# One broadcast copy for two, and two subtractions from GpSimd to VectorE, in a fused transformer kernel

## The chip, the core and the metric

The kernel runs on one core of a Trainium2 chip. The core has TensorE (PE, matmuls into PSUM), VectorE (DVE), ScalarE (ACT), GpSimd (POOL) and SyncE (SP, which here only starts DMAs). Each engine takes its own instructions strictly in their order; they wait for one another through semaphores. The metric is the device time of one execution in microseconds (us), the median of several runs.

## The reference

Two transformer layers, in fp32, over 1024 tokens of width 512, each of the four parts followed by a residual sum and a layer norm. The change touches the first part alone, attention with a latent key and value space and 32 heads:

```python
c_q = hidden_states @ w_q_down                       # 1024 x 192
q_nope = (c_q @ w_q_up_nope)...                      # per head 128
q_rope = _apply_rope((c_q @ w_q_up_rope)...)         # per head 64
c_kv = hidden_states @ w_kv_down                     # 1024 x 64
k_rope = _apply_rope(hidden_states @ w_k_rope)
q_lat = einsum('bhsd,hdr->bhsr', q_nope, wuk)
scores = (q_lat @ c_kv^T + q_rope @ k_rope^T) / sqrt(192), causal
probs = softmax(scores)
out_lat = probs @ c_kv                               # per head 64
out = (out_lat @ wuv^T per head) @ w_out
```

The other parts are a linear layer with a routed low-rank addition, an attention with ALiBi bias, and a gated feed-forward part.

## The kernel before, in words

An fp32 matrix is fed to PE as a sum of two fp32r parts: `h`, a rounded copy (made on ACT), and `l`, the rest (x minus h). A product is then three matmuls (h h, h l, l h; helper `three`, L78). So each q needs a copy `q_h` and a subtraction `q_l`.

`stage_mla` works through the 32 heads in 16 pairs, one round of a loop for each. Round 0 and round 15 are written out, rounds 1 to 14 run in a loop. A round has 16 steps n = 0 to 15: step n is the query tile n // 2 (128 rows) of head n % 2 of the pair. In every step PE computes the scores against the keys up to the diagonal (`score`, ended by the mask matmul of L457), DVE takes the row maximum (`row_max`, L664), ACT the exponential (`exp`, L592), and two steps later PE transposes the result block by block into the two PSUM buffers `tb` (`turn`, L471), from where ACT copies blocks 0 to 3 (L600) and DVE blocks 4 to 7 (L672). The scores of step n go to one of two PSUM tiles `sc`, so `score(n)` waits for `exp(n - 2)`; `turn(n)` waits for `exp(n)` and for each `tb` buffer until the copy of the step before has read it, first `tb0` (ACT's copy), after four blocks `tb1` (DVE's copy).

What else belongs to a pair is spread over the steps by tables, one for each engine: `WORK` (PE), `ACT_WORK`, `DVE_WORK`, `POOL_WORK`, `SP_WORK`. In step n an engine does its score work first, then the entries of its table for n, in their order. The order is fixed by the tables; nothing is scheduled. The entries that matter here:

- `latent`: PE forms the next pair's weights in PSUM bank `mb0` (L421, L422), ACT copies and splits them.
- `query`: PE forms the next pair's q (steps 5 to 9), ACT scales it into `q_f`, `rope` on POOL rotates half of it (with `r_sw`, swapped by small DMAs).
- `split_query`: ACT rounds `q_f` into `q_h` (L585), then POOL subtracts to get `q_l` (L735), 128 x 1024 for each head of the next pair.
- `invert`, `sums`: DVE inverts the sums of the softmax, PE transposes them into `mb0` (L480), DVE copies the 2 rows to `rT` (L643), and SP starts the broadcast `rb<-rT` (L364): row e of `rT` to the 64 partitions of head e. Group g = 0 (queries 0 to 511) is done in step 9, group 1 in step 1 of the next round.
- `values`: PE multiplies the turned probabilities with c_kv (L495). When `rb` is there, DVE multiplies the result by it (`ol_f`, L651): group 0 in step 12, group 1 in step 4 of the next round. ACT rounds (`split_out`, L579), POOL subtracts (`lower_out`, L717).
- `out_weights`, `out`: PE forms wuv times w_out and then the pair's share of the output, which DVE adds to `x_tok` (L659).

The banks `mb0` and `mb1` are shared by all these; a matmul waits until the earlier contents of its bank have been read (`bank_free`).

Of the kernel before, what the change touches and what calls it, by code (L numbers as in the profile page):

```python
# [16 lines left out]
F32 = mybir.dt.float32  # L17
# [3 lines left out]
ALU = mybir.AluOpType  # L21
# [7 lines left out]
BANK = 512  # L29
# [39 lines left out]
def from_one(eng, sem, value):  # L69

    if not (isinstance(value, int) and value <= 0):
        eng.wait_ge(sem, value)
# [177 lines left out]
def stage_mla(nc, io, keep):  # L250

    with ExitStack() as ctx:
# [6 lines left out]
        q_f = [al.sb(f"q_f{e}", [P, S]) for e in range(2)]  # L259
        r_f, r_sw = al.sb("r_f", [P, S]), al.sb("r_sw", [P, S])  # L260
        q_h = [[al.sb(f"q_h{u}{e}", [P, S], F32R) for e in range(2)] for u in range(2)]
# [28 lines left out]

        QUERIES = [(1, 0), (1, 1), (0, 0), (0, 1)]

        WORK = {0: [("out", 0)], 1: [("out", 1), ("sums", 1)], 2: [("values", 1), ("latent", 0)],
                3: [("values", 2), ("out", 2)], 4: [("out", 3), ("values", 3)], 5: [("query", 0)], 6: [("query", 1)],
                7: [("out", 4), ("out", 5)], 8: [("query", 2)], 9: [("query", 3), ("sums", 0)], 10: [("out", 6), ("out", 7)],
                11: [("out_weights", 0)], 12: [("values", 0)]}
        ACT_WORK = {2: [("latent", 0)], 5: [("split_out", 1), ("query", 0)], 6: [("query", 1)], 8: [("query", 2)],
                    9: [("query", 3)], 11: [("split_query", 0), ("out_weights", 0)], 12: [("split_query", 1)],
                    13: [("split_out", 0)]}
        DVE_WORK = {0: [("invert", 1), ("out", 0)], 1: [("out", 1), ("sums", 1)], 3: [("out", 2)],  # L300
                    4: [("out", 3), ("values", 3)], 7: [("out", 4), ("out", 5)], 8: [("invert", 0)],
                    9: [("sums", 0)], 10: [("out", 6), ("out", 7)], 11: [("out_weights", 0)], 12: [("values", 0)]}
        POOL_WORK = [("lower_weights", 0), ("lower_out", 1), ("rope", 0), ("rope", 1),
                     ("split_query", 0), ("split_query", 1), ("lower_out", 0)]
        SP_WORK = [("sums", 1), ("load_q", 0), ("rope", 0), ("rope", 1), ("sums", 0), ("load_o", 0)]

        OUT_BANK = (0, 1, 0, 0, 0, 1, 0, 1)
# [3 lines left out]
        def pair_of(kind, k):  # L311

            if kind in ("latent", "query", "split_query", "lower_weights", "rope", "load_q"):
                return 1
            late = kind == "out" or (kind == "values" and k > 0) or (kind in ("sums", "invert", "split_out", "lower_out") and k == 1)
            return -1 if late else 0
# [38 lines left out]
        with nc.Block() as block:  # L355

            @block.sync
            def _(sp):
                def sums(rnd, p, g):

                    sp.wait_ge(mb_read[0], reads(rnd, "sums", g))
                    half = slice(g * BANK, (g + 1) * BANK)
                    for e in range(2):
                        sp.dma_start(rb[64 * e:64 * e + 64, half],  # L364
                                     rT[e:e + 1, half].unsqueeze(1).to_broadcast([1, 64, BANK])).then_inc(rb_in[g], 16)

                def load_q(rnd, r, k):

# [265 lines left out]
            def _(dve):  # L634
# [4 lines left out]

                def sums(rnd, p, g):  # L640
                    dve.wait_ge(turned_ok, 2 * p + g + 1)
                    from_one(dve, rb_in[g], 32 * p)
                    dve.tensor_copy(rT[:, g * BANK:(g + 1) * BANK], mb[0][0:2, :]).then_inc(mb_read[0], 1)  # L643

                def values(rnd, p, k):
                    g = 0 if k == 0 else 1
                    dve.wait_ge(pv, 2 * p + g + 1)
                    dve.wait_ge(rb_in[g], 32 * (p + 1))
                    from_one(dve, olat_l, 2 * p + g - 1)
                    half = slice(g * BANK, (g + 1) * BANK)  # L650
                    dve.tensor_tensor(ol_f[:, half], mb[g][:], rb[:, half], ALU.mult).then_inc(mb_read[g], 1)  # L651
# [5 lines left out]
                def out(rnd, p, j):  # L657
                    dve.wait_ge(op, 8 * p + j + 1)
                    dve.tensor_tensor(keep.x[:, j, :], mb[OUT_BANK[j]][:], keep.x[:, j, :],  # L659
                                      ALU.add).then_inc(mb_read[OUT_BANK[j]], 1)  # L660

                def row_max(p, n):
                    dve.wait_ge(scores, NS * p + n + 1)
# [12 lines left out]

                def run(rnd, n, u):
                    for kind, k in works(DVE_WORK, rnd, n):
                        work[kind](rnd, rnd + pair_of(kind, k), k)

                def steps(rnd, u):
                    for n in range(NS):
# [20 lines left out]
            def _(pool):  # L703
# [25 lines left out]
                    pool.tensor_tensor(q_f[1][0:64, half], r_f[0:64, half], r_sw[0:64, half], ALU.add).then_inc(qadd, 1)  # L729
                    pool.wait_ge(qadd, 4 * r + 2 * k + 2)  # L730

                def split_query(r, e, u):

                    pool.wait_ge(qh_ok, 2 * r + e + 1)
                    pool.tensor_tensor(q_l[1 - u][e][:], q_f[e][:], q_h[1 - u][e][:].bitcast(F32), ALU.subtract).then_inc(ql_ok, 1)  # L735
                    pool.wait_ge(ql_ok, 2 * r + e + 1)

                work = {"lower_weights": lower_weights, "lower_out": lower_out, "rope": rope}

                def steps(rnd, u):  # L740
                    for kind, k in works({0: POOL_WORK}, rnd, 0):
                        if kind == "split_query":
                            split_query(rnd + 1, k, u)
                        else:
                            work[kind](rnd, rnd + pair_of(kind, k), k)

                rounds(pool, lambda: steps(-1, 1), steps, lambda: steps(PAIRS, 0))

# [1187 lines left out]
```

## Time and profile before

| | |
|---|---|
| median of 3 runs | 1740.96 us (1740.73 to 1741.52) |
| profiled execution, its own time | 1741.52 us |
| its span, first to last instruction | 1739.7 us |
| busy in the span: PE, DVE, ACT, POOL | 1520.0, 965.3, 770.1, 474.2 us |
| `stage_mla` in the span | about 46 to 826 us |
| granted TensorE clock, mean | 0.924 |

Times inside the span are us from its first instruction. A row of a timeline gives start, duration, engine, line, operation, output and inputs, shapes and count; in brackets how long the engine had been idle and what released it. Instructions of one engine overlap a little: the next one starts some 0.1 us before the end shown of the one ahead, so that what an instruction adds to a full engine is the distance from its start to the next start. Of matmuls the ends are modelled, the starts are not.

The rounds of `stage_mla` are alike: the multiplications by `rb` of group 0 start at 105.15, 151.19, 197.41, ... 750.07 us, 46.0 to 46.2 us apart. The round looked at below is the one whose step 13 lies at 335 us.

### The profile page before, as it was taken

What the parts mean: (1) busy time and instruction counts of PE and PEld (TensorE: products, weight loads), DVE (VectorE), ACT (ScalarE), POOL (GpSimd) and SP (SyncE); (2) the same over time, 40 slices, a digit from 0 to 9 for tenths busy, and PEclk for the clock granted to TensorE, in tenths of its full rate; (3) what the DMA queues carried; (4) which work ended last, traced back from release to release, by engine and by line L of the source; (5) the groups of instructions that cost most, each with busy time, mean ns of one, the idle gap of its engine ahead of it and who ended that gap; (6) DMA issues with size and microseconds to landing.
All of it is one profiled execution on the core that took longest, in us unless ns stands there. A gap on an engine that the chain in (4) does not pass through costs nothing. (4 is left out here: it accounts for less than half of the span.)

```text
span 1739.7 us, 25899 instructions
## 1 busy us (share of the span) xinstructions
PE 1520.0 (87%) x9096; PEld 1052.3 (60%) x9096; DVE 965.3 (55%) x1373; ACT 770.1 (44%) x1679; POOL 474.2 (27%) x389
## 2 busy tenths in 40 slices
PE   6599999999999999997689537898998878998994
PEld 4466677776676777664468424444554466776773
DVE  3145555554454555454556937566672265777775
ACT  2365666666556555653211012565665425223221
POOL 0444444444443433320200520000100002443441
PEclk9699999999999999999689856899997799999997
DMA  3244444444444444443300082333350320000001
GB/s 110 56 44 47 38 44 44 44 46 46 46 46 34 43 44 44 36 26 13 133 5 1 0 113 34 50 50 50 59 121 2 120 87 0 0 0 1 0 0 49
DMA packets 58553, 75.18 MB, mean 43 GB/s; under 512 B 19636, under 2 KB 33076, under 8 KB 57976
## 3 DMA queue, kind: packets, MB, share of 16 engines
q1 hardware_dynamic: 57320, 69.91, 29.1%
q0 software_dynamic: 1168, 4.39, 1.9%
q8 instruction: 42, 0.69, 0.2%
q14 instruction: 23, 0.19, 0.0%
HBM read 41.69 MB, written 2.10 MB: 25 GB/s over the span
## 5 line engine op out<-in xcount | busy, mean ns | idle before, releaser
L664 DVE TENSOR_REDUCE nmax<-sc 128x1 f32<-128x128 f32 (+7 forms) x256 | 192.5, 752 | 180.5 <-PE sc L457 180.5
L1368 ACT ACTIVATE l_probs<-l_banks 128x512 f32<-128x512 f32 (+3 forms) x384 | 165.8, 495 | 156.6 <-PE l_banks L1311 120.1
L1397 DVE TENSOR_REDUCE pm<-l_sm 128x2 f32<-128x1024 f32 (+1 forms) x192 | 175.8, 955 | 89.8 <-PE l_sm L1282 48.5
L600 ACT COPY pt<-tb 128x512 f32<-128x512 f32 (+3 forms) x256 | 129.3, 505 | 200.9 <-PE tb L471 198.1
L592 ACT ACTIVATE probs<-sc,nmax 128x128 f32<-128x128 f32 (+7 forms) x256 | 190.6, 744 | 60.7 <-DVE nmax L664 60.5
L471 PE MATMUL tb<-ident,probs 128*128 128x128 f32 x1152 | 175.8, 277 | 2.2 <-ACT pt L600 1.1
L78 PE MATMUL sc<-k_h,q_h 128*128 128x512 f32 (+3 forms) x384 | 144.9, 377 | 22.3 <-POOL q_l L735 14.6
L1282 PE MATMUL l_sm<-kT,qT 64*128 64x512 f32 (+3 forms) x384 | 111.6, 458 | 44.6 <-DMA kT<-gated_early 21.4
L1307 PE MATMUL l_banks<-qT,kT 64*128 64x512 f32 (+3 forms) x384 | 137.2, 461 | 14.5 <-DMA qT<-mT 11.3
L495 PE MATMUL mb<-pt,ckv 128*64 128x512 f32 (+3 forms) x768 | 137.7, 494 | 0.1
L78 PE MATMUL sc<-k_h,q_l 128*128 128x512 f32 (+3 forms) x384 | 133.8, 348 | 0.0
L78 PE MATMUL sc<-k_l,q_h 128*128 128x512 f32 (+3 forms) x384 | 133.6, 348 | 0.0
L471 PEld LDWEIGHTS tb<-ident,probs 128*128 128x128 f32 x1152 | 123.3, 141 | 9.7 <-DVE pt L672 5.6
L659 DVE TENSOR_TENSOR x_tok<-mb,x_tok 128x512 f32<-128x512 f32 x128 | 88.1, 689 | 64.1 <-PE mb L78 62.5
L1307 PEld LDWEIGHTS l_banks<-qT,kT 64*128 64x128 f32 x384 | 63.9, 202 | 90.7 <-ACT l_probs L1368 58.0
L78 PEld LDWEIGHTS sc<-k_h,q_h 128*128 128x128 f32 x384 | 72.9, 190 | 58.7 <-issue 34.8
L1779 ACT CAST a_h<-act_f 128x512 fp32r<-128x512 f32 x28 | 17.4, 621 | 181.3 <-DVE act_f L1831 181.3
L717 POOL TENSOR_TENSOR ol_l<-ol_f,ol_h 128x512 fp32r<-128x512 f32 x32 | 41.3, 1291 | 197.8 <-ACT ol_h L579 197.8
L1826 DVE RECIPROCAL den<-den 128x512 f32<-128x512 f32 x28 | 93.9, 3353 | 1.0
L1282 PEld LDWEIGHTS l_sm<-kT,qT 64*128 64x128 f32 x384 | 55.3, 208 | 61.3 <-DVE pm L1397 28.8
L735 POOL TENSOR_TENSOR q_l<-q_f,q_h 128x1024 fp32r<-128x1024 f32 x32 | 75.9, 2372 | 49.8 <-ACT q_h L585 49.7
L495 PEld LDWEIGHTS mb<-pt,ckv 128*64 128x64 f32 x768 | 49.7, 136 | 65.6 <-issue 57.4
(293 smaller groups left out, 3324.4 us busy)
## 6 DMA issues: line engine op xcount, KB each, us to landing
wout<-in_w_out SPq DMA_DIRECT2D x16, 512.0 KB, 7.2
r_sw<-r_f SPq DMA_DIRECT2D x128, 64.0 KB, 2.0
rb<-rT SPq DMA_DIRECT2D x64, 128.0 KB, 9.0
qT<-gated_early SPq DMA_DIRECT2D x96, 64.0 KB, 3.5
nope_t<-in_nope_by_dim SPq DMA_DIRECT2D x16, 192.0 KB, 5.7
gated_early<-in_L_attn_w_qkv SPq DMA_DIRECT2D x1, 3072.0 KB, 15.7
kT<-gated_early SPq DMA_DIRECT2D x48, 64.0 KB, 2.8
kT<-stage SPq DMA_DIRECT2D x48, 64.0 KB, 2.4
```

What stands on the lines that cost most here:

```text
L78: last = pe.matmul(out, l, r, start=start and n == 0, stop=stop and n == len(terms) - 1)
L471: last = pe.transpose(tb[TB[g]][:, b, :], probs[n % 4][:, (j0 + b) * P:(j0 + b + 1) * P], keep.ident[:])
L495: last = pe.matmul(mb[g][64 * e:64 * e + 64, off:BANK], keep.ckv[:, j, :], pt[g][:, e, j, off:BANK], start=(j == 0), stop=(j == 4 * g + 3))
L592: act.activation(probs[s][:, 0:w], sc[n % 2][:, 0:w], ACT.Exp, bias=nmax[:, s:s + 1], accum_out=ssum[:, n:n + 1]).then_inc(exped, 1)
L600: act.copy(pt[i // 4][:, e, j0:j0 + nb, (i % 4) * P:(i % 4 + 1) * P], tb[TB[g]][:, 0:nb, :]).then_inc(pt_act, 1)
L659: dve.tensor_tensor(keep.x[:, j, :], mb[OUT_BANK[j]][:], keep.x[:, j, :], ALU.add).then_inc(mb_read[OUT_BANK[j]], 1)
L664: dve.tensor_reduce(nmax[:, n % 4:n % 4 + 1], sc[n % 2][:, 0:(n // 2 + 1) * P], AX.X, ALU.max, negate=True).then_inc(negmax, 1)
L1282: last = pe.matmul(dst[:, par, 0:w], qT[b][r, s, i * P:(i + 1) * P], kT[b][r, s, c0:c0 + w], start=True, stop=not diagonal)
L1307: last = pe.matmul(banks[:, at, 0:w], kT[b][r, h // 2, j * P:(j + 1) * P], qT[b][r, h // 2, q0:q0 + w], start=True, stop=not diagonal)
L1368: act.activation(probs[(NC * g + c) % RING][:, h, 0:w], banks[:, (E_STEPS * g + n) % SLOTS, 0:w], ACT.Exp).then_inc(exped, 1)
L1397: dve.tensor_reduce(pm[g % 2][:, 2 * s:2 * s + 2, i, half], slot(("m", g, n))[:, :, 0:w], AX.X, ALU.max, negate=True).then_inc(freed, 1)
L1826: dve.reciprocal(den[:], den[:]).then_inc(rec_ok, 1)
```

## The change

Four edits:

1. `rb<-rT` is one DMA with all 128 partitions as its destination (source 2 rows, each read 64 times), in place of two DMAs with 64. The semaphore counts go from 32 to 16 a pair.
2. The two subtractions `q_l` go from POOL (L735) to DVE, to steps 13 and 14.
3. On ACT the rounding `q_h` moves from steps 11 and 12 to 12 and 13, in step 13 behind `split_out`.
4. On PE in step 2, `latent` stands ahead of `values(1)`.

```diff
-        WORK = {0: [("out", 0)], 1: [("out", 1), ("sums", 1)], 2: [("values", 1), ("latent", 0)],
+        WORK = {0: [("out", 0)], 1: [("out", 1), ("sums", 1)], 2: [("latent", 0), ("values", 1)],
...
-                    9: [("query", 3)], 11: [("split_query", 0), ("out_weights", 0)], 12: [("split_query", 1)],
-                    13: [("split_out", 0)]}
+                    9: [("query", 3)], 11: [("out_weights", 0)], 12: [("split_query", 0)],
+                    13: [("split_out", 0), ("split_query", 1)]}
...
-                    9: [("sums", 0)], 10: [("out", 6), ("out", 7)], 11: [("out_weights", 0)], 12: [("values", 0)]}
-        POOL_WORK = [("lower_weights", 0), ("lower_out", 1), ("rope", 0), ("rope", 1),
-                     ("split_query", 0), ("split_query", 1), ("lower_out", 0)]
+                    9: [("sums", 0)], 10: [("out", 6), ("out", 7)], 11: [("out_weights", 0)], 12: [("values", 0)],
+                    13: [("split_query", 0)], 14: [("split_query", 1)]}
+        POOL_WORK = [("lower_weights", 0), ("lower_out", 1), ("rope", 0), ("rope", 1), ("lower_out", 0)]
...
-                    for e in range(2):
-                        sp.dma_start(rb[64 * e:64 * e + 64, half],
-                                     rT[e:e + 1, half].unsqueeze(1).to_broadcast([1, 64, BANK])).then_inc(rb_in[g], 16)
+                    sp.dma_start(rb[:, half], rT[:, half].unsqueeze(1).to_broadcast([2, 64, BANK])).then_inc(rb_in[g], 16)
...
-                    dve.wait_ge(rb_in[g], 32 * (p + 1))
+                    dve.wait_ge(rb_in[g], 16 * (p + 1))
...
+                def split_query(r, e, u):
+
+                    dve.wait_ge(qh_ok, 2 * r + e + 1)
+                    dve.tensor_tensor(q_l[1 - u][e][:], q_f[e][:], q_h[1 - u][e][:].bitcast(F32), ALU.subtract).then_inc(ql_ok, 1)
...
-                def split_query(r, e, u):
-
-                    pool.wait_ge(qh_ok, 2 * r + e + 1)
-                    pool.tensor_tensor(q_l[1 - u][e][:], q_f[e][:], q_h[1 - u][e][:].bitcast(F32), ALU.subtract).then_inc(ql_ok, 1)
-                    pool.wait_ge(ql_ok, 2 * r + e + 1)
```

The order on VectorE at the end of a round, steps 12 to 15 of round 0 (all rounds but the last have it), before:

```order
L655 TENSOR_TENSOR wo_l<-mb,wo_h 128x512
L664 TENSOR_REDUCE nmax<-sc 128x1
L672 COPY pt<-tb 128x2x128
L651 TENSOR_TENSOR ol_f<-mb,rb 128x512
L664 TENSOR_REDUCE nmax<-sc 128x1
L672 COPY pt<-tb 128x2x128
L664 TENSOR_REDUCE nmax<-sc 128x1
L672 COPY pt<-tb 128x3x128
L664 TENSOR_REDUCE nmax<-sc 128x1
L672 COPY pt<-tb 128x3x128
```

The same place of the changed kernel (where lines have moved by three):

```order
L653 TENSOR_TENSOR wo_l<-mb,wo_h 128x512
L667 TENSOR_REDUCE nmax<-sc 128x1
L675 COPY pt<-tb 128x2x128
L649 TENSOR_TENSOR ol_f<-mb,rb 128x512
L667 TENSOR_REDUCE nmax<-sc 128x1
L675 COPY pt<-tb 128x2x128
L663 TENSOR_TENSOR q_l<-q_f,q_h 128x1024
L667 TENSOR_REDUCE nmax<-sc 128x1
L675 COPY pt<-tb 128x3x128
L663 TENSOR_TENSOR q_l<-q_f,q_h 128x1024
L667 TENSOR_REDUCE nmax<-sc 128x1
L675 COPY pt<-tb 128x3x128
```

The two subtractions now stand ahead of the row maxima of steps 14 and 15, and the second also ahead of the last copy of `turn(13)`.

The order on PE in step 2 of the loop's rounds, before (`sc` are scores, the rows of `nope_t` are `latent`, those of `pt` are `values(1)`):

```order
L480 MATMUL mb<-ident,rinv 2x128 x4
L72 REGISTER_ALU
L78 MATMUL sc<-k_h,q_h 128x256
L78 MATMUL sc<-k_l,q_h 128x256
L78 MATMUL sc<-k_h,q_l 128x256
L457 MATMUL sc<-mask,ident_b 128x128
L471 MATMUL tb<-ident,probs 128x128
L72 REGISTER_ALU
L495 MATMUL mb<-pt,ckv 64x512 x4
L418 ISA
L72 REGISTER_ALU
L421 MATMUL mb<-wuk,nope_t 128x64
```

And of the changed kernel:

```order
L455 MATMUL sc<-mask,ident_b 128x128
L469 MATMUL tb<-ident,probs 128x128
L416 ISA
L72 REGISTER_ALU
L419 MATMUL mb<-wuk,nope_t 128x64
L420 MATMUL mb<-wuk,nope_t 64x64
L419 MATMUL mb<-wuk,nope_t 128x64
L420 MATMUL mb<-wuk,nope_t 64x64
L72 REGISTER_ALU
L493 MATMUL mb<-pt,ckv 64x512 x4
```

`latent` writes bank `mb0`, which the transposed sums of L480 still fill until DVE's copy to `rT` has read them; `values(1)` writes `mb1`.

## Rows read from the trace of the kernel before

**Rows 1.** Windows: busy us of PE, PEld, DVE, ACT, POOL; clock, DMA share, GB/s.
```profile
315.00:360.00 45.00, 44.69 (x270) 31.36 (x268) 23.17 (x39) 26.60 (x62) 18.23 (x14) 1.00 0.48 44
...
72.00:82.00 10.00, 8.29 (x35) 7.03 (x35) 1.99 (x5) 4.25 (x16) 3.99 (x4) 0.50 0.00 1
```

**Rows 2.** Timeline of PE at a round's end; columns: start, duration, then what.
```profile
334.93 0.23 PE L457 MATMUL sc<-mask,ident_b 128*128 128x128 bf16 x1
...
338.44 0.50 PE L78 MATMUL sc<-k_h,q_h 128*128 128x512 f32 x1 [0.25 <-ACT probs L592]
...
341.38 1.23 PE L471 MATMUL tb<-ident,probs 128*128 128x128 f32 x8
342.36 0.48 PE L78 MATMUL mb<-wo_h,ol_h 128*128 128x512 f32 x1
```

**Rows 3.** Timeline of DVE in the same stretch.
```profile
335.57 0.69 DVE L651 TENSOR_TENSOR ol_f<-mb,rb 128x512 f32<-128x512 f32 x1 [2.44 <-DMA rb<-rT]
336.18 1.08 DVE L664 TENSOR_REDUCE nmax<-sc 128x1 f32<-128x896 f32 x1
...
337.50 1.22 DVE L664 TENSOR_REDUCE nmax<-sc 128x1 f32<-128x1024 f32 x1
338.64 0.55 DVE L672 COPY pt<-tb 128x384 f32<-128x384 f32 x1
340.20 1.22 DVE L664 TENSOR_REDUCE nmax<-sc 128x1 f32<-128x1024 f32 x1 [1.02 <-PE sc L457]
341.35 0.55 DVE L672 COPY pt<-tb 128x384 f32<-128x384 f32 x1
```

**Rows 4.** Timeline of ACT in the same stretch.
```profile
333.83 1.03 ACT L585 CAST q_h<-q_f 128x1024 fp32r<-128x1024 f32 x1
...
338.80 0.59 ACT L600 COPY pt<-tb 128x512 f32<-128x512 f32 x1
339.28 1.13 ACT L592 ACTIVATE probs<-sc,nmax 128x1024 f32<-128x1024 f32 x1
```

**Rows 5.** The page's group of `q_l` on POOL.
```profile
L735 POOL TENSOR_TENSOR q_l<-q_f,q_h 128x1024 fp32r<-128x1024 f32 x32 | 75.9, 2372 | 49.8 <-ACT q_h L585 49.7
```

**Rows 6.** Tile `k_l`: durations in ns, least, median, most.
```profile
L246 DVE TENSOR_TENSOR k_l<-k_f,k_h x2: 673/674/675, 36.8 to 45.0; 128x512 fp32r<-128x512 f32 x2
```

**Rows 7.** Timeline of SP: the issues of group 0.
```profile
324.19 1.15 SPq L364 DMA_DIRECT2D rb<-rT  x2
```

**Rows 8.** DMA from 326 to 329 us, `rb` alone: packets, MB, share of 16 engines.
```profile
q1 hardware_dynamic: 41, 0.08, 93.1%
```

**Rows 9.** DMA from 316 to 317.5 us, `r_sw` alone (32 partitions to 32).
```profile
DMA packets 120, 0.18 MB, mean 118 GB/s; under 512 B 34, under 2 KB 34, under 8 KB 120
...
q1 hardware_dynamic: 120, 0.18, 48.2%
```

**Rows 10.** DMA from 335.2 to 336.5 us, mostly `wout` from HBM.
```profile
DMA packets 267, 0.44 MB, mean 342 GB/s; under 512 B 55, under 2 KB 55, under 8 KB 267
```

**Rows 11.** Timeline of all engines in step 2 of the next round.
```profile
345.88 0.67 DVE L643 COPY rT<-mb 2x512 f32<-2x512 f32 x1
...
345.94 0.28 PE L471 MATMUL tb<-ident,probs 128*128 128x128 f32 x1
...
346.15 1.94 PE L495 MATMUL mb<-pt,ckv 128*64 128x512 f32 x8
```

**Rows 12.** Timeline ahead of the first pair's scores.
```profile
68.67 1.99 ACT L585 CAST q_h<-q_f 128x1024 fp32r<-128x1024 f32 x2 [9.58 <-POOL q_f L729]
69.85 4.76 POOL L735 TENSOR_TENSOR q_l<-q_f,q_h 128x1024 fp32r<-128x1024 f32 x2 [1.27 <-ACT q_h L585]
...
72.34 0.45 PE L78 MATMUL sc<-k_h,q_h 128*128 128x128 f32 x1 [14.56 <-POOL q_l L735]
```

**Rows 13.** Timeline in the last round, step 6, and behind it.
```profile
774.28 0.50 PE L78 MATMUL sc<-k_h,q_h 128*128 128x512 f32 x1 [1.99 <-ACT probs L592]
...
817.52 0.69 DVE L651 TENSOR_TENSOR ol_f<-mb,rb 128x512 f32<-128x512 f32 x1 [4.90 <-DMA rb<-rT]
```

More of the change, by code:

```diff
@@ L641, in sums @@
                     dve.wait_ge(turned_ok, 2 * p + g + 1)
-                    from_one(dve, rb_in[g], 32 * p)
+                    from_one(dve, rb_in[g], 16 * p)
                     dve.tensor_copy(rT[:, g * BANK:(g + 1) * BANK], mb[0][0:2, :]).then_inc(mb_read[0], 1)
@@ L678, in run @@
                     for kind, k in works(DVE_WORK, rnd, n):
-                        work[kind](rnd, rnd + pair_of(kind, k), k)
+                        if kind == "split_query":
+                            split_query(rnd + 1, k, u)
+                        else:
+                            work[kind](rnd, rnd + pair_of(kind, k), k)
                 def steps(rnd, u):
@@ L741, in steps @@
                     for kind, k in works({0: POOL_WORK}, rnd, 0):
[L742 to L745, printed above, removed]
+                        work[kind](rnd, rnd + pair_of(kind, k), k)
                 rounds(pool, lambda: steps(-1, 1), steps, lambda: steps(PAIRS, 0))
```

## The prediction, made before the changed kernel ran

> **What bounds the kernel now.** I read the windows first. In a 45 us piece of the attention loop PE is busy for 44.7 us at full clock, DVE for 23, ACT for 27, POOL for 18 [rows 1]. So PE sets the pace there, and work moved between the others is worth something only where PE waits. The timelines then show where that is: at the round's end, in a chain that alternates between DVE, ACT and PE. It is the same in all rounds: they start 46.0 to 46.2 us apart.
>
> The chain begins with DVE in step 12, which multiplies by `rb` and has waited 2.44 us for that DMA [rows 3]. Behind it, in order, stand the row maxima of steps 13 (336.18) and 14 (337.50), though the scores of step 13 were done at about 335.2 (mask matmul 334.93 [rows 2]; in step 15 a maximum starts 0.26 us after such a row). PE's score(15) waits for exp(13) until 338.44 [rows 2]. DVE takes the maximum of step 15 at 340.20, after 1.02 us idle, and the copy out of `tb1` of turn(13) from 341.35 to 341.90 [rows 3]. turn(14) on PE starts at 341.38, stops after four blocks for that copy, and only 0.46 us after its end, at 342.36, the next matmuls, out(0), start [rows 2]. From there PE runs full again. So what delays DVE's last copy delays PE by as much, once a round.
>
> **The subtractions on DVE.** On POOL one takes 2.37 us [rows 5]. DVE's time for it does not stand in the trace. The nearest row is the same operation with half the columns, 674 ns [rows 6]. A row maximum of 896 columns takes 1.08 and of 1024 takes 1.22 [rows 3], about 1.05 to 1.1 ns a column, so 1024 columns take about 1.22 us, of which some 0.09 overlap with the next instruction: 1.13 us each. The bounds are 1.0 (a slope of 0.9) and 1.35 (twice the half). I walk DVE through the round with rb unchanged: the first stands where the maximum of step 14 began, 337.50 to 338.63. Its `q_h` is ready: it takes the place of ACT's copy that now starts at 333.83 [rows 4]. Maximum 14 to 339.77 (1.14 as now), copy to 340.23 (0.46 as now), second subtraction to 341.36. Its `q_h` on ACT follows `split_out`, where now the copy of 338.80 starts [rows 4], and ends near 339.84, in time. Maximum 15 starts at 341.36 where it now starts at 340.20. That is 2.26 us of new work less 1.10 us of slack: 1.16 us late. `tb1` is free at 343.06, and out(0) starts 1.16 us later. ACT's own path is later too: its extra copy (1.03 less the overlap of 0.09) puts exp(14) at 340.23 instead of 339.28 [rows 4] and the `tb0` copy's end near 341.9, so turn(14) could start near 342.0; that is before 343.1, so it hides behind DVE. POOL's `lower_out` is over at 340.3 and out of the way.
>
> Price: 15 rounds (the last has no next pair) x (1.16 - e), where e is how much earlier `rb` lands, since the whole chain hangs on it. e counts up to 0.99: then the maximum of step 13 waits for its scores (336.18 - 335.19).
>
> **The one DMA.** Two issues start at 324.19 [rows 7]. While they run, 41 packets of 2 KB in 3 us keep 16 engines 93% busy: 1.09 us a packet on an engine, 28 GB/s together [rows 8]. So all engines queue for one source, 68 ns a packet. Before `rb`, small DMAs with 32 source partitions show 86 such packets in 1.5 us at 48% (with the 34 tiny ones counted as nothing): at most 135 ns each [rows 9]. From HBM to all partitions it is 342 GB/s, 21 an engine, under 96 ns [rows 10]. 128 packets at 68 ns are 8.7 us, whichever engines carry them. By this the merged DMA gains the late second issue and the ragged start and end of 16 queues. Of the 11.4 us from the first issue to DVE's start (324.19 to 335.57), 2.7 are not data; I give e = 0.5, and bounds of 0.99 (all that counts) and -0.5 (a slower start).
>
> The Trainium skill, DMA: Bandwidth & Descriptors, "Why a DMA increments its semaphore by 16 and not by 1", says that a DMA runs on the largest number up to 16 that divides both patterns' slowest dimension, which for a source of 2 rows is two engines. No row here shows such a DMA. By the sum above it would take 64 packets x 135 ns = 8.6 us, so e stays at about 0.5; rival C below is what could go wrong with few engines.
>
> **latent ahead of values(1).** PE ends turn(0) at 346.15 and now goes on with values(1) in `mb1`. `latent` needs `mb0`, which DVE reads (to `rT`) from 345.88 to 346.55 [rows 11]. PE would wait until 346.60: 0.45 us, and nothing stands behind it that could fill in. Both pieces have the same length in either order, and what gets earlier by it (ACT's split of the weights, the loads of SP) is not waited for by a full PE. It needs both pieces in one round: rounds 1 to 14, 14 x 0.45 = 6.3 us. Bounds: 0.2 if DVE's copy comes a little sooner relative to PE, 0.7.
>
> **Start.** Ahead of the first pair PE waits 14.56 us, at last for `q_l` [rows 12]. POOL starts the first at 69.85 and two take 4.76. On DVE the first ends at 71.0 instead of 72.2 and the second near 72.1 instead of 74.6. Step 0 starts 1.3 us earlier; step 2, which follows step 1 at once, 2.4 to 2.6 earlier. PE has half its clock there (0.50 from 72 to 82 us [rows 1]); if that lasts to the same time, half of the gain is lost. I take -2.0 (bounds -1.2 and -2.6).
>
> **Last pair and drain.** The last round lacks the next pair's matmuls, so `rb` is waited for more openly: PE waits 1.99 us for an exponential behind it in step 6 and then everything waits for the last `rb` until 817.52 [rows 13]. With the round's group 0 that is three places with e each: -3e = -1.5. SP's saved issue, and POOL's 4.7 us a round, are on no path.
>
> **Sum.** 15 x (1.16 - 0.5) = 9.9; + 6.3 - 2.0 - 1.5 = +12.7 us. The profiled execution took 1741.52 (span 1739.7), so 1754.2 by its own time; it is the slowest of the three runs, and from the median 1740.96 it is 1753.7. I say 1754.
>
> **Rivals.**
> - *A: the wait for `rb` shrinks enough to pay for DVE's work.* With e at its cap of 0.99: 15 x 0.17 + 6.3 - 2.0 - 3.0 = +3.9, 1745. For it: 2.7 us of the DMA's time are no data. Against it: the fixed start is in every DMA.
> - *B: not slower.* The 68 ns a packet belong to one source partition, not to a port that both rows share; now all packets of row 0 go first, and with both rows read at once the data takes about 64 x 96 ns = 6.1 us, so `rb` lands about 3 us sooner. In the loop no more than 0.99 counts, but the drain gains all 3.0 (its DVE idle is 4.90) and the last round 2.0 + 0.5: 2.6 + 6.3 - 2.0 - 5.5 = +1.4, so 1742, and a little more at the start makes it faster. It decides from about 3 us sooner. Against it: `r_sw` reads many partitions and still pays up to 135 ns. The Trainium skill, SBUF — State Buffer, "Door 1: The DMA port swizzle", puts partitions 0 to 3 on one port of some 27 GB/s; the 28 GB/s of [rows 8] agree.
> - *C: the merged DMA is slower.* If few engines carry it, they may not keep 135 ns a packet. Each 16 ns more a packet over 64 packets are 1 us, and since DVE stands at `rb` in both groups nothing hides it: at 1 us later than now 15 x 2.16 + 6.3 - 2.0 + 3 = +39.7, 1781; and the far bound, 1.09 us a packet, is 70 us a copy. It decides from 150 ns a packet.
> - *D: DVE's subtraction is dearer*, because both inputs come from SBUF and POOL works beside it: at 1.35 each, 15 x 0.44 = +6.6 more, 1761.
>
> **Chances.** Forecast and its own range 1748 to 1763 (e from 0 to 0.8, D in part): 0.58. A (1742.5 to 1748): 0.14. B: 0.10. C: 0.10. D and sums above 1763 without C: 0.08. This kernel's measurement tells about 0.2%, 3.5 us, from no change. Faster by more: the better half of B, 0.06. Within: the rest of B and the lower part of A, 0.12. Slower: 0.82. The range reaches from B's tie, 1741, to 1770, which takes in the upper bounds of the terms except for C's far part.
>
> **What the changed profile would show.** Per round: rounds 46.06 + 1.1 = about 47.2 us apart; DVE without idle time ahead of the maximum of step 15, two subtractions of about 1.2 us; out(0) 0.46 us after DVE's copy from `tb1`; PE waiting 0.45 us ahead of `latent`, for DVE's `rT`; from the issue to `ol_f` about 10.9 instead of 11.4 us, at a smaller share of DMA engines if only two carry it. Rounds under 46.6 us apart would mean A; a wait for `rb` that is longer than 2.44 us, C; one that is gone, B. I am wrong in kind if DVE's subtractions fall into idle time that I have not seen.

## The result: 1782.6 us, slower by 2.5%

| | before | after |
|---|---|---|
| median | 1740.85 us (1735.70 to 1741.52, 4 runs) | 1782.60 us (1776.57 to 1787.01, 4 runs) |
| profiled execution, its own time | 1741.52 | 1780.87 |
| its span | 1739.7 | 1779.1 |
| end of `stage_mla` (first `n_st` behind it) | 826.05 | 867.40 |
| one round of it | 46.06 | 48.93 |

The ratio is 1.025, 95% interval 1.0219 to 1.0283. I had forecast 1754 and a range up to 1770: the direction was right, it was given less than a third of its size. All of it lies in the attention stage, which ends 41.35 us later; the rest of the span is 1.95 us shorter. The page after; in the page before the first slices of the DMA line are 32444444 and q1 has 29.1%:

```profile
DMA  3211111111111111110400054233332140000001
...
q1 hardware_dynamic: 56360, 69.90, 16.3%
...
L649 DVE TENSOR_TENSOR ol_f<-mb,rb 128x512 f32<-128x512 f32 x32 | 22.1, 692 | 129.1 <-DMA rb<-rT 124.8
```

The same wait in the trace before, of the tile `rb`:

```profile
  DMA rb<-rT: 79.8, 31
```

The same bytes now keep the DMA engines less than half as busy in the attention loop, and yet DVE waits 124.8 us for `rb`, where before it was 79.8. The lower share fits fewer engines, the longer wait a later landing.

One whole round (from `ol_f` of group 0 to the next), first of before, then of after. The columns are those of [rows 1]:

```profile
335.57:381.63 46.06, 45.75 (x274) 32.25 (x273) 23.77 (x40) 27.74 (x63) 18.94 (x15) 1.00 0.46 43
```

```profile
346.38:395.31 48.93, 46.27 (x273) 32.41 (x272) 25.89 (x41) 27.74 (x63) 14.28 (x12) 1.00 0.16 41
```

PE's idle time went from 0.31 to 2.66 us a round at the same clock. (The 0.52 us more of busy time is in modelled ends: the same matmuls stand in more separate stretches. Only the starts are measured.) The list of PE's waits in the stage says for whom; columns: total us, times, longest. Before:

```profile
PE sc L78 <- POOL q_l L735: 14.6, 1, 14.6
PE mb L78 <- POOL ol_l L717: 6.5, 2, 6.1
PE sc L78 <- ACT probs L592: 6.4, 18, 2.0
```

After:

```profile
PE tb L469 <- DVE pt L675: 21.2, 30, 2.4
PE sc L78 <- DVE q_l L663: 16.6, 14, 13.4
PE mb L78 <- POOL ol_l L723: 9.2, 11, 7.1
...
PE tb L469 <- ACT pt L598: 5.4, 16, 0.7
PE mb L419 <- DVE rT L641: 5.3, 14, 0.4
```

Three waits that matter below are new or recur in the rounds: for DVE's copies out of `tb1` (30 times), for DVE's `rT` ahead of `latent` (14 times), and for `ol_l` ahead of an `out` (11 times instead of 2). Two shorter ones recur as well, for ACT's copies (16 times) and for the second `q_l` (13 times besides the first pair's, 0.2 to 0.3 us each). Both lie inside the chain walked through next, ahead of the wait on which it ends.

**The walk of DVE.** DVE after, from `ol_f` of group 0, answering to [rows 3]:

```profile
346.38 0.69 DVE L649 TENSOR_TENSOR ol_f<-mb,rb 128x512 f32<-128x512 f32 x1 [4.36 <-DMA rb<-rT]
346.99 1.08 DVE L667 TENSOR_REDUCE nmax<-sc 128x1 f32<-128x896 f32 x1
...
348.32 1.22 DVE L663 TENSOR_TENSOR q_l<-q_f,q_h 128x1024 fp32r<-128x1024 f32 x1
349.45 1.22 DVE L667 TENSOR_REDUCE nmax<-sc 128x1 f32<-128x1024 f32 x1
350.58 0.55 DVE L675 COPY pt<-tb 128x384 f32<-128x384 f32 x1
351.05 1.21 DVE L663 TENSOR_TENSOR q_l<-q_f,q_h 128x1024 fp32r<-128x1024 f32 x1
352.18 1.22 DVE L667 TENSOR_REDUCE nmax<-sc 128x1 f32<-128x1024 f32 x1
353.32 0.55 DVE L675 COPY pt<-tb 128x384 f32<-128x384 f32 x1
```

And PE beside it, answering to [rows 2]:

```profile
348.46 0.55 PE L469 MATMUL tb<-ident,probs 128*128 128x128 f32 x3 [0.90 <-DVE pt L675]
349.25 0.50 PE L78 MATMUL sc<-k_h,q_h 128*128 128x512 f32 x1 [0.25 <-ACT probs L590]
...
351.29 0.95 PE L469 MATMUL tb<-ident,probs 128*128 128x128 f32 x7 [0.30 <-ACT pt L598]
...
353.92 0.66 PE L469 MATMUL tb<-ident,probs 128*128 128x128 f32 x4 [0.39 <-DVE pt L675]
354.33 0.48 PE L78 MATMUL mb<-wo_h,ol_h 128*128 128x512 f32 x1
```

DVE has no idle time between `ol_f` and the last copy. From `ol_f` to out(0) it is 354.33 - 346.38 = 7.95 us; before it was 342.36 - 335.57 = 6.79 [rows 2, 3]. The difference is 1.16, the number of the prediction.

**The landing of rb.** `ol_f` stands 13.06 us behind the start of DVE's copy to `rT`, before 12.06; in group 1 it is 13.11 and 12.05. In [rows 3] DVE waited 2.44 us, here 4.36. SP's one issue ends 0.59 us after its start instead of 1.15 for two [rows 7]. The DMA view from 336 to 339 us, 2 to 5 us behind the issue:

```profile
DMA packets 36, 0.07 MB, mean 25 GB/s; under 512 B 0, under 2 KB 0, under 8 KB 36
...
q1 hardware_dynamic: 36, 0.07, 11.3%
```

11.3% of 16 engines are 1.8 engines. So two carry it, each packet keeps its engine 0.113 x 16 x 3 / 36 = 151 ns busy, and the two start one every 167 ns each. Together that is 12 packets per us, one each 83 ns, where [rows 8] has 41 in 3 us, one each 73 ns. 128 packets take 10.7 us at this pace, and 9.4 at that of before. That is 1.3 us lost, against some 0.3 us gained at the start and end of the copy: from the issue to `ol_f` it is 12.35 us (334.03 to 346.38) instead of 11.38.

**Step 2 and step 4 of the next round**, PE and DVE after, answering to [rows 11]:

```profile
357.85 0.67 DVE L641 COPY rT<-mb 2x512 f32<-2x512 f32 x1
...
357.91 0.28 PE L469 MATMUL tb<-ident,probs 128*128 128x128 f32 x1
...
358.57 0.43 PE L419 MATMUL mb<-wuk,nope_t 128*128 128x64 f32 x2 [0.38 <-DVE rT L641]
```

```profile
374.15 0.50 PE L469 MATMUL tb<-ident,probs 128*128 128x128 f32 x3
...
374.83 0.49 PE L78 MATMUL mb<-wo_h,ol_h 128*128 128x512 f32 x1 [0.18 <-POOL ol_l L723]
```

From the turn to the next piece it is 0.66 us, before 346.15 - 345.94 = 0.21 [rows 11]: 0.45 more. But from there to the next `out`, over both pieces and the whole of step 3, it is 5.57 us (358.57 to 364.14) instead of 5.73 (346.15 to 351.88), which gives 0.16 back: 0.29 net. The second fence shows a wait that I had not foreseen: out(4) waits for `ol_l` of group 1, and starts 0.68 us behind the turn, where before it was 0.25, so 0.43 more. Before:

```profile
361.92 0.50 PE L471 MATMUL tb<-ident,probs 128*128 128x128 f32 x3
...
362.17 0.48 PE L78 MATMUL mb<-wo_h,ol_h 128*128 128x512 f32 x1
```

The round is then explained: 1.16 (DVE) + 1.00 (`rb` of group 0) + 0.29 (`latent`) + 0.43 (out(4), `rb` of group 1) = 2.88, measured 2.87. Over the stage: 14 rounds give 40.2, the last pair 3.3, the drain 1.0 and its last matmuls 0.5; up to the first `ol_f` (105.15, now 101.58) 3.6 are given back. That is +41.4, measured 41.35.

### The profile page after: what moved, and what is told of

Same layout as the page of the kernel before. It is cut to its first block and busy times, and to the rows that moved or that the text cites. A ratio compares the mean times of both kernels' runs of the same rounds, so it can differ in the third digit from the quotient of the medians.

```text
span 1779.1 us, 25849 instructions
## 1 busy us (share of the span) xinstructions
PE 1525.7 (86%) x9096; PEld 1054.4 (59%) x9096; DVE 1000.4 (56%) x1405; ACT 770.3 (43%) x1679; POOL 399.0 (22%) x357
## 5 line engine op out<-in xcount | busy, mean ns | idle before, releaser
L469 PE MATMUL tb<-ident,probs 128*128 128x128 f32 x1152 | 177.3, 277 | 26.6 <-DVE pt L675 21.2
L1304 PE MATMUL l_banks<-qT,kT 64*128 64x512 f32 (+3 forms) x384 | 137.0, 461 | 14.2 <-DMA qT<-mT 10.9
L657 DVE TENSOR_TENSOR x_tok<-mb,x_tok 128x512 f32<-128x512 f32 x128 | 88.2, 689 | 70.4 <-PE mb L78 68.8
L649 DVE TENSOR_TENSOR ol_f<-mb,rb 128x512 f32<-128x512 f32 x32 | 22.1, 692 | 129.1 <-DMA rb<-rT 124.8
L493 PEld LDWEIGHTS mb<-pt,ckv 128*64 128x64 f32 x768 | 53.8, 136 | 61.2 <-issue 54.7
```

Source lines behind the costliest of these rows:

```text
L469: last = pe.transpose(tb[TB[g]][:, b, :], probs[n % 4][:, (j0 + b) * P:(j0 + b + 1) * P], keep.ident[:])
L493: last = pe.matmul(mb[g][64 * e:64 * e + 64, off:BANK], keep.ckv[:, j, :], pt[g][:, e, j, off:BANK], start=(j == 0), stop=(j == 4 * g + 3))
L1304: last = pe.matmul(banks[:, at, 0:w], kT[b][r, h // 2, j * P:(j + 1) * P], qT[b][r, h // 2, q0:q0 + w], start=True, stop=not diagonal)
```

## The experiments

Each time is a median of several runs, with its ratio to the kernel before on the same chip. Since the time of one kernel spreads by some 0.5% to 1% from run to run, I read the round of the loop in the trace first, and the time second. Within a trace the rounds of the loop agree to 0.1 to 0.3 us (with 4 rows only to 1.6), and I compare their typical length. Theory 1: the merged DMA alone makes `rb` 1.0 us later, and the rest is DVE's walk. Its rival: `rb` is late because the subtractions on DVE and the new order on PE crowd something ahead of it.

**The changed kernel with its two DMAs back.**

```diff
-                    sp.dma_start(rb[:, half], rT[:, half].unsqueeze(1).to_broadcast([2, 64, BANK])).then_inc(rb_in[g], 16)
+                    for e in range(2):
+                        sp.dma_start(rb[64 * e:64 * e + 64, half],
+                                     rT[e:e + 1, half].unsqueeze(1).to_broadcast([1, 64, BANK])).then_inc(rb_in[g], 16)
...
```

> The changed kernel with the two 64-partition DMAs restored, all else as changed. Theory 1 (the merged DMA itself lands 1.0 us later; the rest costs what the walk through the round says): from DVE's copy to rT to the multiplication by rb 12.06 us again instead of 13.06, out(4) no longer waits, a round takes 46.06 + 1.16 (DVE) + 0.29 (latent first) = 47.5 us, 1741 + 15 x 1.16 + 14 x 0.29 - 1.2 = about 1761 us. Theory 2 (rb is late because of the moved work, whichever DMA carries it): 13.06 us and 48.9 us a round stay, about 1781 us.

Measured: 1764.2 us (1757.7 to 1768.0), ratio 1.0104 (1.0068 to 1.014). Rounds of 47.51 us, `ol_f` 12.06 us behind `rT`. Late `rb` goes with the merged form, and it is half of the loss: 1.42 of the 2.87 us a round.

**The merged DMA alone, in the kernel before.**

```diff
-                    for e in range(2):
-                        sp.dma_start(rb[64 * e:64 * e + 64, half],
-                                     rT[e:e + 1, half].unsqueeze(1).to_broadcast([1, 64, BANK])).then_inc(rb_in[g], 16)
+                    sp.dma_start(rb[:, half], rT[:, half].unsqueeze(1).to_broadcast([2, 64, BANK])).then_inc(rb_in[g], 16)
...
-                    from_one(dve, rb_in[g], 32 * p)
+                    from_one(dve, rb_in[g], 16 * p)
...
```

> The kernel before with the merged DMA alone. Theory 1: 13.06 us from rT to the multiplication, two DMA engines busy at about 167 ns a packet; the chain at the round's end starts 1.00 us later and out(4) waits 0.4 us for group 1: about 47.5 us a round, 1741 + 15 x 1.4 + 3 = about 1765 us. Theory 2: 12.06 us and 46.06 us a round, 1741 us.

Measured: 1765.4 us (1757.5 to 1772.9), ratio 1.0131 (1.0076 to 1.0187). Rounds of 47.70 us (+1.65), `ol_f` 13.07 us behind `rT`. The rival falls: nothing else need be changed to make `rb` a microsecond late. And 1.65 is more than that microsecond. Step 4 of its loop shows the rest. The turn starts at 369.08 and out(4) 0.87 us behind it, before 0.25, so 0.62 more (in the changed kernel, with `latent` ahead, it was 0.43):

```profile
369.95 0.49 PE L78 MATMUL mb<-wo_h,ol_h 128*128 128x512 f32 x1 [0.38 <-POOL ol_l L715]
```

**The subtractions on DVE alone** (with ACT's new order; PE's order and the two DMAs as before).

```diff
-                    9: [("query", 3)], 11: [("split_query", 0), ("out_weights", 0)], 12: [("split_query", 1)],
-                    13: [("split_out", 0)]}
+                    9: [("query", 3)], 11: [("out_weights", 0)], 12: [("split_query", 0)],
+                    13: [("split_out", 0), ("split_query", 1)]}
...
-                    9: [("sums", 0)], 10: [("out", 6), ("out", 7)], 11: [("out_weights", 0)], 12: [("values", 0)]}
+                    9: [("sums", 0)], 10: [("out", 6), ("out", 7)], 11: [("out_weights", 0)], 12: [("values", 0)],
+                    13: [("split_query", 0)], 14: [("split_query", 1)]}
```

> The kernel before with the two subtractions on DVE in steps 13 and 14 and the roundings on ACT in steps 12 and 13 (no merged DMA, latent behind values). The walk through the round: 1.16 us a round, 47.2 us a round, start 1.2 to 2 us earlier: 1741 + 17.4 - 1.5 = about 1757 us. Rival (ACT's later path or POOL's load hides or adds to it): a round other than 47.2 by more than 0.3 us.

Measured: 1757.2 us (1749.7 to 1763.0), ratio 1.0074 (1.0051 to 1.0097). Rounds of 47.21 us, +1.15.

**latent ahead of values(1) alone.**

```diff
-        WORK = {0: [("out", 0)], 1: [("out", 1), ("sums", 1)], 2: [("values", 1), ("latent", 0)],
+        WORK = {0: [("out", 0)], 1: [("out", 1), ("sums", 1)], 2: [("latent", 0), ("values", 1)],
```

> The kernel before with latent ahead of values(1) alone. From the changed kernel's trace the wait of 0.45 us for DVE's rT is partly paid back by a cheaper change from latent to values: 0.29 us a round, 46.35 us a round, 14 x 0.29 = +4, about 1745 us. The prediction's price was 0.45: +6.3, 1747 us. Rival (something later in the round absorbs it): 46.06 us a round, 1741 us.

Measured: 1747.4 us (1743.3 to 1751.4), ratio 1.0022 (0.9999 to 1.0046). Rounds of 46.35 us, +0.30. The time by itself can't be told from no change, the round can.

Now the pace itself. Two readings of it: it belongs to the two engines (a 2 KB packet costs an engine 167 ns), or to a path out of their partitions that the source rows share. The next runs copy each source row several times (DVE's reciprocal writes every value more often, PE transposes it to more rows), so that the merged DMA has more source rows.

**4 source rows, in partitions 0 to 3** (merged DMA in the kernel before).

```diff
-        rinv, rT, rb = al.sb("rinv", [P, 2, ST]), al.sb("rT", [2, S]), al.sb("rb", [P, S])
+        rinv, rT, rb = al.sb("rinv", [P, 2, ST * 2]), al.sb("rT", [4, S]), al.sb("rb", [P, S])
...
+                    sp.dma_start(rb[:, half], rT[:, half].unsqueeze(1).to_broadcast([4, 32, BANK])).then_inc(rb_in[g], 16)
...
+                        last = pe.transpose(mb[0][0:4, i * P:(i + 1) * P], rinv[:, g, 4 * i:4 * i + 4], keep.ident[:])
...
+                    dve.reciprocal(rinv[:, g, :].rearrange("p (n k) -> p n k", k=2),
+                                   ssum[:, ST * g:ST * (g + 1)].unsqueeze(2).to_broadcast([P, ST, 2])).then_inc(inv, 1)
...
```

> The kernel before with the merged DMA, but rT holds each of the two rows twice (DVE's reciprocal writes every inverse twice, PE turns 4 columns instead of 2), so the source has 4 rows, in partitions 0 to 3. Theory 1 (the merged DMA was late because two DMA engines carried it, and the source rows of partitions 0 to 3 share one path of 28 to 30 GB/s): four engines, about 273 ns a packet, 128 x 68 ns = 8.7 us of data, 12.0 us or a little less from rT to the multiplication, rounds of 46.0 us, about 1741 us. Theory 2 (each row has its own path): about 90 ns a packet, data in 3 us, DVE does not wait for rb any more. Theory 3 (one DMA in place of two is what costs, not the number of engines): 13.06 us as in the merged kernel, 1765 us.

Measured: 1775.4 us (1772.3 to 1782.6), ratio 1.019 (1.0139 to 1.024), rounds of about 48.3 us. The expectation by theory 1, 46.0 us and 1741, missed. From 338 to 341 us, 2 to 5 us behind the issue:

```profile
q1 hardware_dynamic: 36, 0.07, 23.2%
```

Twice the engines (3.7 of 16 busy), 309 ns a packet instead of 151, and the same 36 packets. So more engines do not raise the pace, and each is busy for longer. Why `ol_f` came another 0.5 us later behind the issue than with 2 rows (12.87 for 12.35 us) at the same rate isn't explained.

**16 source rows, in partitions 0 to 15.**

```diff
+                    sp.dma_start(rb[:, half], rT[:, half].unsqueeze(1).to_broadcast([16, 8, BANK])).then_inc(rb_in[g], 16)
...
```

> As the run with 4 rows, with every row 8 times: 16 source rows in partitions 0 to 15. Theory 1: 16 engines, four groups of partitions with a path each, data in about 128 x 68 / 4 = 2.2 us, rb there 4 to 5 us after rT; DVE's wait for it goes, the maximum of step 13 starts at its scores, 0.99 us earlier in the round: 45.1 us a round, out(4) of the last pair and the drain no longer wait: 1741 - 15 x 0.96 - 2.5 - 3.4 = about 1721 us, the fastest so far. Theory 2 (PE's waits at the round's end have another cause than rb): 46.0 us a round, 1735 us by the drain alone.

Measured: 1726.4 us (1723.5 to 1730.5), ratio 0.9895 (0.9847 to 0.9943), rounds of 45.42 us. `rb` lands 4.4 us after the issue, before 9.0 (each of its two DMAs by itself). From 344.5 to 346.5 us, 1.4 to 3.4 behind the issue:

```profile
DMA packets 98, 0.20 MB, mean 100 GB/s; under 512 B 0, under 2 KB 0, under 8 KB 98
```

Four times the rate of 4 rows, out of four times as many partitions; and the wait for `rb` is gone from DVE. This kernel beats both. But the round is 0.64 us shorter and not the 0.96 that I had expected: `ol_f` now waits for PE's product instead (37.6 us in 31 waits), and PE itself hardly waits any more in the rounds.

**16 source rows and the subtractions on DVE.**

```diff
+                    sp.dma_start(rb[:, half], rT[:, half].unsqueeze(1).to_broadcast([16, 8, BANK])).then_inc(rb_in[g], 16)
...
+                    13: [("split_query", 0)], 14: [("split_query", 1)]}
...
```

> 16 source rows and the two subtractions on DVE (ACT, DVE and POOL as in the changed kernel, latent behind values(1)). Theory 1: DVE's new 2.26 us less 1.10 us of slack cost 1.16 us also without the wait for rb: 46.2 us a round, start 1.2 us earlier, about 1736 to 1738 us. Theory 2 (the subtractions cost only because DVE is late from rb; with rb early they fit): 45.1 us a round, 1720 us.

Measured: 1734.0 us (1726.7 to 1745.3), ratio 0.9939 (0.9906 to 0.9971), rounds of 46.30 us: 0.88 above the kernel with 16 rows alone. So with `rb` out of the way DVE's extra work still costs PE, for `pt` of `tb1`, if less than 1.16.

**8 source rows, in partitions 0 to 7, and then only rows 0 and 4 of them.** These two separate the number of engines from the place of the rows.

```diff
+                    sp.dma_start(rb[:, half], rT[:, half].unsqueeze(1).to_broadcast([8, 16, BANK])).then_inc(rb_in[g], 16)
...
```

```diff
+                    sp.dma_start(rb[:, half], rT[0:8:4, half].unsqueeze(1).to_broadcast([2, 64, BANK])).then_inc(rb_in[g], 16)
...
```

> The kernel before with one DMA for rb, each source row copied four times (8 rows in partitions 0 to 7, so 8 engines by the rule that the run with 2 rows and the run with 4 rows followed). Theory P: partitions 0 to 3 share one path that gives 12 packets of 2 KB per us whatever the number of engines (25 GB/s with 2 engines and with 4), and partitions 4 to 7 have their own. Then 24 packets per us, data 5.3 us, rb lands about 6.6 us after the issue; that is before PE has the product in the bank, so the round is as with 16 rows, 45.4 us, and the time 1727 us. Theory E: the number of rows or engines sets nothing and the merged form has one path of 12 per us for all low partitions: it lands 12.3 us after the issue, rounds of 47.7 to 48.3 us, 1765 to 1775 us.

> As the run with 8 rows, but the DMA reads only rows 0 and 4 of them (2 source rows again, 2 engines, in different groups of four partitions). The extra rows cost the same as in the run with 8 rows. Theory P, that a path shared by partitions 0 to 3 held the two engines to 167 ns a packet: with the rows on two paths each engine goes at its own pace, at most the 135 ns of rows 9, so 64 packets take 8.6 us or less, rb lands 10.2 us after the issue or earlier, rounds of 45.0 to 46.0 us, 1726 to 1740 us. Theory E, that an engine by itself needs 167 ns for such a packet: as the merged DMA alone, 12.1 to 12.4 us from issue to landing, rounds of 47.7 us, 1765 us.

Measured: 1725.5 us (1718.7 to 1732.0), ratio 0.9928 (0.9899 to 0.9956), and 1719.1 us (1717.5 to 1727.8), ratio 0.9891 (0.9855 to 0.9926), rounds of 45.45 us in both. The DMA view of 3 us, about 2 to 5 behind the issue, with 8 rows:

```profile
DMA packets 73, 0.15 MB, mean 50 GB/s; under 512 B 0, under 2 KB 0, under 8 KB 73
...
q1 hardware_dynamic: 73, 0.15, 48.3%
```

With rows 0 and 4 alone:

```profile
DMA packets 76, 0.16 MB, mean 52 GB/s; under 512 B 0, under 2 KB 0, under 8 KB 76
...
q1 hardware_dynamic: 76, 0.16, 13.3%
```

This settles what holds the pace. The last kernel has two source rows and two engines like the changed one, and moves twice as much: 84 ns a packet (0.133 x 16 x 3 / 76) instead of 151. Only the place of the second row differs, partition 4 instead of 1. With eight engines the rate is no higher, and each is then busy for 318 ns a packet, about as with 4 rows (309): again four engines on one path. An engine with a path to itself does a 2 KB packet in 84 ns; what was slow is the shared path of partitions 0 to 3, at 25 to 28 GB/s whether 2, 4 or 16 engines draw on it. The Trainium skill says the same under SBUF — State Buffer, "Door 1: The DMA port swizzle": groups of four partitions take turns on the ports, so partitions 0 and 1 share one and partition 4 has another. DVE's wait moves to PE, here in the list of what ended the idle time before `ol_f`:

```profile
L650 DVE TENSOR_TENSOR ol_f<-mb,rb x32: 681/692/693, 102.8 to 800.0; 128x512 f32<-128x512 f32 x32
...
  PE mb L493: 37.8, 31
```

**Rows 0 and 4, with the two DMAs of before.**

```diff
                     for e in range(2):
...
-                                     rT[e:e + 1, half].unsqueeze(1).to_broadcast([1, 64, BANK])).then_inc(rb_in[g], 16)
+                                     rT[4 * e:4 * e + 1, half].unsqueeze(1).to_broadcast([1, 64, BANK])).then_inc(rb_in[g], 16)
...
```

> As the run with two rows apart (rows 0 and 4 of 8), but with the two DMAs of before, one for each row. It tells whether the gain comes from the place of the rows alone. If the two DMAs run one behind the other on their 16 engines, only one path works at a time and nothing is gained: 13 to 14 packets per us, rb lands 11.4 us after the issue as before, rounds of 46.1 us, 1741 us. If the engines carry both at once, both paths work: 24 to 28 per us, landing at 6 to 7 us, rounds of 45.4 us, 1720 to 1727 us. I expect the first, since before has 41 packets in 3 us at 93% busy and shows no sign of a second stream.

Measured: 1724.9 us (1720.5 to 1727.9), ratio 0.9908 (0.9877 to 0.9938), rounds of 45.45 us. I had expected nothing of it and was wrong about the time: the later DMA lands 8.9 us after its issue at most, and that is early enough in the loop.

```profile
DMA to landing us min/median/max: 6.3/7.4/8.9
```

In the kernel before the same row reads 6.9/9.0/10.9. But the rate does not double here. The DMA view 2 to 5 us behind the first issue, this kernel and then the one before:

```profile
q1 hardware_dynamic: 38, 0.08, 84.6%
```

```profile
q1 hardware_dynamic: 39, 0.08, 88.4%
```

In that stretch it is one path's rate, 26 and 27 GB/s, as if the two DMAs still ran one behind the other; since the second lands sooner, they must overlap later on. So the 52 GB/s of rows 0 and 4 are shown for the merged DMA alone. Merging is not needed for the gain in the loop; what it adds shows in the drain, where DVE still waits 3.17 us for `rb` with two DMAs and not at all with one.

**The changed kernel, whole, with rows 0 and 4.**

```diff
-                    sp.dma_start(rb[:, half], rT[:, half].unsqueeze(1).to_broadcast([2, 64, BANK])).then_inc(rb_in[g], 16)
+                    sp.dma_start(rb[:, half], rT[0:8:4, half].unsqueeze(1).to_broadcast([2, 64, BANK])).then_inc(rb_in[g], 16)
...
```

> The changed kernel, whole, with its one DMA reading rows 0 and 4 of 8 instead of rows 0 and 1. If the merged DMA's path was all that made my prediction wrong, what is left is the price of the other edits: rounds of 45.45 (rows apart alone) + 0.88 (subtractions on VectorE, from the run with 16 rows) + 0.3 (latent first) = 46.6 us, 0.5 above the rounds of before, less about 1.2 us at the start: with 15 rounds some 18 us above the run with rows apart, 1737 us, and faster than before by 0.2% or so. If the round stays above 47 us, the edits hinder one another in another way.

Measured: 1737.5 us (1733.5 to 1741.8), ratio 0.9979 (0.9959 to 0.9999), rounds of 46.60 us. The sum of the parts holds. PE's waits in its stage, against the list of the changed kernel above:

```profile
PE sc L78 <- DVE q_l L664: 16.8, 15, 13.2
PE tb L469 <- DVE pt L676: 5.8, 15, 0.4
PE mb L419 <- DVE rT L642: 5.5, 14, 0.4
PE mb L78 <- POOL ol_l L724: 3.3, 2, 2.8
```

21.2 us of waits for `pt` have become 5.8, and the 11 waits for `ol_l` are two. One row's partition is worth 45 us in this kernel (1782.6 to 1737.5, by runs on different chips against the same kernel before: 1.025 to 0.998).

## Why the prediction was wrong

**What bounds the kernel: right.** PE sets the pace, and before the change it loses time in the rounds only behind DVE's chain at `rb`. The losses found later sit on that chain, on group 1's like it, or at `latent`, the third place that the prediction named.

**The subtractions on DVE: right.** 1.22 us each forecast, 1.215 measured (1.211 to 1.224); 1.16 us a round forecast, 1.16 and, alone, 1.15 measured. Rival D (1.35 each) is out. Reading slopes from the row maxima [rows 3] was better than doubling the half size [rows 6].

**The one DMA: this step failed.** It read "128 packets at 68 ns are 8.7 us, whichever engines carry them", and made of it e = +0.5, 10.9 us from the issue to `ol_f`. Measured: 83 ns, 10.7 us of data, 12.35 us in all, e = -1.00. The data took 2.0 us more than in the sum, the rest 0.5 less. That the merged DMA would run on two engines was taken up, from the Trainium skill, DMA: Bandwidth & Descriptors, "Why a DMA increments its semaphore by 16 and not by 1", and the share of 11.3% agrees. But the price per packet of such an engine was taken from [rows 9], and there 32 source partitions are read, over several paths. It says nothing of an engine that shares its path with another. There is a second slip: [rows 8] gives 1.09 us / 16 = 68 ns as busy time, while 41 packets in 3 us are one each 73 ns. The step from 73 to 83 ns is what the merged DMA really lost against the two of before; that it comes with the merged form is shown by the two runs that take the merging back or make it alone, why it comes is not. My bound of -0.5 rested on "a slower start" and had no room for a slower stream. So of the 30 us between the forecast's 12.7 and the 43.0 measured (below), 15 x 1.5 + 3 x 1.5 = 27 are this one term.

**The rivals on `rb`: C happened, for another reason than it gave.** It named the outcome (a merged DMA that is slower), the point (150 ns a packet; 151 busy and 167 from start to start were measured) and the price, 1781 at 1 us later. Its reason was that few engines may not keep 135 ns a packet. They can: 84 ns each from partitions 0 and 4. What they could not do is go faster than the path that they share, and four engines on it were no faster. A and B had `rb` landing sooner. B's path for each source partition is refuted by the same runs, as partitions 0 and 1 read at once give 25 GB/s. A's cap was nearly right: with `rb` early and the subtractions on DVE a round took 46.30 us for 47.21, 0.91 less where 0.99 was taken. I gave C 0.10 for want of a row. The bounds that I could have drawn, from the 96 ns of [rows 10] to 1.09 us a packet, were wide, and a cost without a row deserved more chance on its bad side.

**latent ahead of values(1): the wait right, the price too high.** 0.45 us of wait was forecast and measured. That "both pieces have the same length in either order" was wrong: up to the next `out` 0.16 us come back, so it costs 0.29 (0.30 alone), not 0.45.

**The wait at out(4): missing.** Group 1's `rb` had 0.47 us to spare before (`ol_l` ends at 361.70, out(4) starts at 362.17). With e = +0.5 that doesn't matter, with -1.0 it costs 0.43 a round, 6 us in all. Rival C should have had it. Its 39.7 came near the measured 41.35 in part by luck: it lacks these 6.0 and the 0.5 of the last matmuls, and against that stand 2.2 too much for `latent`, 1.0 too little gained at the start, and the 1.6 us by which the traced execution of before was late (under Start).

**Start: larger than forecast.** From the first `q_h` to score(0) it is 2.45 us, before 3.67 [rows 12]:

```profile
68.13 2.36 DVE L663 TENSOR_TENSOR q_l<-q_f,q_h 128x1024 fp32r<-128x1024 f32 x2 [23.30 <-ACT q_h L583]
...
69.50 0.45 PE L78 MATMUL sc<-k_h,q_h 128*128 128x128 f32 x1 [13.43 <-DVE q_l L663]
```

That is -1.22, where 1.3 was worked out. From `q_h` to the first `rT` it is 21.39 instead of 24.36 us, -2.97, where I took -2.0. The clock has a part in it. Before, PE is busy for 1.29 of the 5 us from 70 to 75 and goes from half to full clock in the slice from 80 to 85; after, it is busy for 4.92 of the same 5 us and goes to full clock one slice earlier. Before, then after:

```profile
70.00:75.00 5.00, 1.29 (x6) 1.17 (x6) 0.29 (x1) 1.12 (x3) 4.54 (x2) 0.50 0.00 0
...
80.00:85.00 5.00, 5.00 (x25) 3.86 (x24) 1.48 (x4) 3.20 (x10) 1.41 (x2) 0.75 0.27 74
```

```profile
70.00:75.00 5.00, 4.92 (x22) 4.19 (x22) 1.50 (x4) 2.15 (x9) 0.00 (x0) 0.50 0.00 0
75.00:80.00 5.00, 5.00 (x26) 3.91 (x26) 1.54 (x3) 4.06 (x12) 1.45 (x2) 0.77 0.20 60
```

The run with 16 rows and the subtractions on DVE shows how large that part is. PE is as busy there from 70 to 75 us (4.91 of 5), but the granted clock stays at 0.50 until 80 us, and from `q_h` to `rT` it takes 22.77 us (66.84 to 89.61): some 1.4 of the 2.97 us go with the earlier clock, and an earlier start did not bring it in that execution.

(The profiled execution of before also reached `q_h` 1.6 us late, 68.67 for 67.05 in the changed kernel. Of the runs that leave everything ahead of it alone, three stand at 68.8 to 69.1 and four at 67.0 to 67.5, so this is not the change's.)

**Last pair and drain: 3e, right in form.** `rb` is 1.0 us late there too (22.99 to 23.99 us from one `ol_f` to the last).

With the measured terms the sum is 15 x 2.16 + 14 x (0.29 + 0.43) + 3.0 - 3.0 = 42.5; measured, without those 1.6 us, 43.0.

## What to carry to other kernels

The broadcast out of partitions 0 and 1 was bound by the path that the source rows share, not by the number of DMA engines. Where a copy like it stands in the chain, try source rows in partitions 0 and 4 before anything else, and read the rate (packets in a stretch) and the busy share together, since a falling share at an equal rate means fewer engines and nothing won. A price for a transfer that no row shows must come from a row with the same source partitions; where there is none, leave room for it on the bad side. Work moved from an idle engine to one that stands in the chain costs its length less the slack right behind it; here a walk through one round gave that to 0.01 us.

## What the runs showed of the hardware

- A DMA whose source has 2 rows keeps 1.8 of the 16 engines busy (11.3%), one with 4 rows 3.7 (23.2%), one with 8 rows 7.7 (48.3%).
- 2 KB packets out of partitions 0 to 3 go at 25 GB/s on 2 engines and on 4, and at 28 GB/s on 16 [rows 8]. The engines' busy time grows with their number: 151, 309 and 1090 ns a packet, against 84 where an engine has a path to itself. The busy time of a DMA engine thus contains its waiting for that path.
- From partitions 0 and 4, two engines reach 52 GB/s at 84 ns a packet; from partitions 0 to 7, eight engines 50 GB/s; from 0 to 15, sixteen 100 GB/s. All this is one merged DMA; two DMAs of 16 engines, one from partition 0 and one from 4, went at 26 GB/s in the stretch looked at.
- Why 16 engines draw 13.7 packets per us from one path and 2 or 4 only 12 was not tried and stays open.
